# Softplus of a selective scan: three of its additions made on TensorE in PSUM, one VectorE instruction in place of three; rings of three and copies moved on ScalarE

## The diff under test

Softplus is written in the form dt = x/2 + |x/2| + ln(1 + e), with e = exp(-|x|). The projection is scaled by half (wdl times 0.5, once), so the PSUM bank holds x/2. ScalarE makes |x/2| into a buffer of its own, e = exp(-2 |x/2|), -1 - e, and ln(1 + e) directly from e. TensorE adds |x/2|, ln(1 + e) and e to the bank by three matmuls of 128x512 with the identity, and one VectorE instruction makes dt = ((-1 - e) + 1) + bank. The VectorE instruction stands behind the fourth scan of a step instead of the first. The first item of a chunk starts a step earlier, as do the xdbl projection and the turned C. The y copies, the xdbl copy and the C copy stand behind other decays on ScalarE. h and dBu have three buffers each and the scaled blocks twelve; GpSimd's product of a step is one instruction of six blocks, and TensorE adds all blocks of a step one step later.

```diff
-HALF = KT // 2
...
-DELTA_AT = {2 * k: k for k in range(KT)}
+DELTA_AT = {-1: 0, 2: 1, 4: 2, 6: 3, 8: 4, 10: 5}
...
-XDBL_AT, TURN_C_AT = {-3: 0}, {-2: 0}
+XDBL_AT, TURN_C_AT = {-4: 0}, {-3: 0}
 ABS_EXP_AT, LOG_AT, FINISH_AT, DU_AT = (later(DELTA_AT, steps) for steps in (0, 1, 2, 3))
...
-SC_RING = 8
+SC_RING = 12
+H_RING, DBU_RING = 3, 3
...
             def times_u(m, i):
                 pool.wait_ge(dt_ready, KT * m + i + 1)
                 pool.tensor_tensor(du[:, m % 2, i, :], dt[:, m % 2, i, :], u_of(m, i), ALU.mult).then_inc(du_ready, 1)
...
             def state(g):
...
-                b = bb[:, pair % 2, n % 2, :].unsqueeze(1).broadcast_to([128, HALF, T])
-                for half in range(2):
-                    ks = slice(half * HALF, (half + 1) * HALF)
-                    pool.wait_ge(du_ready, KT * c + (half + 1) * HALF)
-                    wait(pool, scanned, KT * (g - 2) + (half + 1) * HALF)
-                    pool.tensor_tensor(dbu[:, g % 2, ks, :], du[:, c % 2, ks, :], b, ALU.mult).then_inc(dBu_ready, 1)
+                b = bb[:, pair % 2, n % 2, :].unsqueeze(1).broadcast_to([128, KT, T])
+                pool.wait_ge(du_ready, KT * (c + 1))
+                wait(pool, scanned, KT * (g - DBU_RING + 1))
+                pool.tensor_tensor(dbu[:, g % DBU_RING, :, :], du[:, c % 2, :, :], b, ALU.mult).then_inc(dBu_ready, 1)
...
             def abs_of_delta(m, i):
-                item = KT * m + i
-                act.wait_ge(delta_psum, item + 1)
-                wait(act, softplus_head, item - 1)
-                act.activation(ee[:, i % 2, :], delta_bank(m, i)[:, :], ACT.Abs).then_inc(abs_done, 1)
+                act.wait_ge(delta_psum, KT * m + i + 1)
+                act.activation(ab[:, i % 2, :], delta_bank(m, i)[:, :], ACT.Abs).then_inc(abs_done, 1)
             def exp_of_abs(m, i):
                 act.wait_ge(abs_done, KT * m + i + 1)
-                act.activation(ee[:, i % 2, :], ee[:, i % 2, :], ACT.Exp, scale=-1.0).then_inc(exp_neg_done, 1)
-            def add_one(m, i):
-                item = KT * m + i
-                act.wait_ge(exp_neg_done, item + 1)
-                wait(act, softplus_rest, item - 1)
-                act.activation(ww[:, i % 2, :], ee[:, i % 2, :], ACT.Copy, bias=1.0).then_inc(one_plus_exp, 1)
+                act.activation(ee[:, i % 2, :], ab[:, i % 2, :], ACT.Exp, scale=-2.0).then_inc(exp_neg_done, 1)
+            def minus_one_plus_exp(m, i):
+                act.wait_ge(exp_neg_done, KT * m + i + 1)
+                act.activation(ww[:, i % 2, :], ee[:, i % 2, :], ACT.Copy, bias=-1.0, scale=-1.0).then_inc(one_plus_exp, 1)
             def log_of_sum(m, i):
-                item = KT * m + i
-                act.wait_ge(one_plus_exp, item + 1)
-                wait(act, dt_ready, item - 1)
-                act.activation(ll[:, i % 2, :], ww[:, i % 2, :], ACT.Ln).then_inc(ln_done, 1)
+                act.wait_ge(exp_neg_done, KT * m + i + 1)
+                act.activation(ll[:, i % 2, :], ee[:, i % 2, :], ACT.Ln, bias=one).then_inc(ln_done, 1)
...
                 for k in range(2, KT):
                     if is_state(g):
                         decay(g, k)
-                    if done is not None and k < 2 + PAIRS:
-                        copy_y(done, k - 2)
+                    if k == 2 and g % N == Y_OUT_AT + 1 and 0 < g // N <= NCH:
+                        copy_y(g // N - 1, 2)
                     if is_state(g - 1):
                         scale_block(g - 1, k - 2)
-                if made := piece(g + 1, XDBL_AT):
+                if is_state(g + 1):
+                    decay(g + 1, 0)
+                if done is not None:
+                    copy_y(done, 0)
+                if made := piece(g, XDBL_AT):
                     reverse_rest(made[0])
                 if made := piece(g - 1, XDBL_AT):
                     copy_xdbl(made[0])
                 if made := piece(g - 1, TURN_C_AT):
                     copy_c(made[0])
-                if is_state(g + 1):
-                    decay(g + 1, 0)
                 if made := piece(g, ABS_EXP_AT):
                     abs_of_delta(*made)
                 if made := piece(g, LOG_AT):
-                    add_one(*made)
+                    minus_one_plus_exp(*made)
                 if is_state(g + 1):
                     decay(g + 1, 1)
+                if done is not None:
+                    copy_y(done, 1)
                 if made := piece(g, ABS_EXP_AT):
                     exp_of_abs(*made)
                 if made := piece(g, LOG_AT):
...
+            dve.tensor_scalar(wdl[:, :], wdl[:, :], 0.5, None, ALU.mult)
...
-            def head_of_softplus(m, i):
-                dve.wait_ge(exp_neg_done, KT * m + i + 1)
-                delta = delta_bank(m, i)[:, :]
-                dve.scalar_tensor_tensor(delta, delta, 0.0, ee[:, i % 2, :], ALU.max, ALU.add).then_inc(softplus_head, 1)
-            def rest_of_softplus(m, i):
+            def finish_softplus(m, i):
                 item = KT * m + i
                 dve.wait_ge(one_plus_exp, item + 1)
-                dve.wait_ge(softplus_head, item + 1)
-                delta = delta_bank(m, i)[:, :]
-                dve.scalar_tensor_tensor(delta, ww[:, i % 2, :], -1.0, delta, ALU.add, ALU.subtract).then_inc(softplus_rest, 1)
-            def finish_softplus(m, i):
-                item = KT * m + i
-                dve.wait_ge(ln_done, item + 1)
-                dve.wait_ge(softplus_rest, item + 1)
+                dve.wait_ge(softplus_added, 3 * (item + 1))
                 wait(dve, decay_ready, KT * N * (m - 1))
                 wait(dve, du_ready, KT * (m - 1))
-                dve.tensor_tensor(dt[:, m % 2, i, :], ll[:, i % 2, :], delta_bank(m, i)[:, :], ALU.subtract) \
+                dve.scalar_tensor_tensor(dt[:, m % 2, i, :], ww[:, i % 2, :], 1.0, delta_bank(m, i)[:, :], ALU.add, ALU.add) \
                     .then_inc(dt_ready, 1)
             def scan(g, k):
                 n = g % N
                 dve.wait_ge(decay_ready, KT * g + k + 1)
-                dve.wait_ge(dBu_ready, 2 * g + k // HALF + 1)
+                dve.wait_ge(dBu_ready, g + 1)
                 if k == 0:
-                    wait(dve, h_turned, TB * (g - 1))
-                    wait(dve, carry_kept, g - 1)
-                dve.tensor_tensor_scan(h[:, g % 2, k, :], DA[k % 2][:, :], dbu[:, g % 2, k, :], carry[:, n, k:k + 1],
+                    wait(dve, h_turned, TB * (g - H_RING + 1))
+                    wait(dve, carry_kept, g - H_RING + 1)
+                dve.tensor_tensor_scan(h[:, g % H_RING, k, :], DA[k % 2][:, :], dbu[:, g % DBU_RING, k, :], carry[:, n, k:k + 1],
                                        ALU.mult, ALU.add).then_inc(scanned, 1)
             for g in STEPS:
-                if is_state(g):
-                    scan(g, 0)
-                if made := piece(g, FINISH_AT):
-                    finish_softplus(*made)
-                if is_state(g):
-                    scan(g, 1)
-                if made := piece(g, LOG_AT):
-                    head_of_softplus(*made)
-                if is_state(g):
-                    for k in range(2, KT):
+                for k in range(KT):
+                    if is_state(g):
                         scan(g, k)
-                if made := piece(g, LOG_AT):
-                    rest_of_softplus(*made)
+                    if k == 3 and (made := piece(g, FINISH_AT)):
+                        finish_softplus(*made)
             barrier(dve, 1)
...
+            def add_to_delta(m, i, made, part):
+                pe.wait_ge(made, KT * m + i + 1)
+                pe.matmul(delta_bank(m, i)[:, :], ident, part[:, i % 2, :], start=False, stop=True, skip_group_check=True) \
+                    .then_inc(softplus_added, 1)
...
                 if is_state(g - 1):
                     turn_h(g - 1, 0)
                     turn_h(g - 1, 1)
-                if is_state(g - 2):
-                    add_block(g - 2, 2)
-                    add_block(g - 2, 3)
-                if is_state(g - 1):
-                    turn_h(g - 1, 2)
-                    add_block(g - 1, 0)
-                    turn_h(g - 1, 3)
-                    add_block(g - 1, 1)
+                if made := piece(g, LOG_AT):
+                    add_to_delta(*made, abs_done, ab)
+                if made := piece(g, FINISH_AT):
+                    add_to_delta(*made, ln_done, ll)
+                for b in range(TB):
+                    if b >= 2 and is_state(g - 1):
+                        turn_h(g - 1, b)
+                    if is_state(g - 2):
+                        add_block(g - 2, b)
+                if made := piece(g, LOG_AT):
+                    add_to_delta(*made, exp_neg_done, ee)
```

More of the change, by code:

```diff
@@ L214, in vmamba_then_s6 @@
         assert at_taps + 2 * 9 * 128 <= ARENA
[L220 to L223, removed]
+        (dt, du, dbu, h, bb, ab, uu, ee, ww, ll, xd, ys, sc) = lay(0, [
```

(18 more changed lines are left out.)

## The program it belongs to

```python
x_dbl = xl @ W_x
dt_r, Bm, Cm = x_dbl[..., :6], x_dbl[..., 6:22], x_dbl[..., 22:]
delta = jax.nn.softplus(dt_r @ W_delta + b_delta)
def step(h, inps):
    u_t, dt, B_t, C_t = inps
    dA = jnp.exp(dt[:, :, None] * A)
    h = dA * h + (dt * u_t)[:, :, None] * B_t[:, None, :]
    y = jnp.einsum('bdn,bn->bd', h, C_t) + Dv * u_t
    return (h, y)
```

## The kernel as it stood

| | before |
| --- | --- |
| median of 3 runs | 3232.26 us |
| the profiled execution: its time, its span | 3222.12 us, 3220.3 us |
| first and last start of a scan of layer 0 (L1170) | 240.2 us, 2532.9 us |
| VectorE busy over the span | 2799.7 us (87%) |
| GpSimd busy | 2394.9 us (74%) |
| ScalarE busy | 2373.6 us (74%) |
| TensorE matmul busy | 2255.1 us (70%) |

### Its profile

The page is one execution under the profiler, slowest core; times in us unless marked ns, Lnnn a source line. Parts: engine busy times, 40 slices in busy tenths (PEclk is TensorE's granted clock), DMA queues, the critical chain, the costliest instruction groups (busy, mean ns, idle before and its releaser), DMA issues. The chain is left out here.

```text
span 3220.3 us, 41810 instructions; the slowest of 8 cores (3167.8 to 3220.3 us)
## 1 busy us (share of the span) xinstructions
PE 2255.1 (70%) x12536; PEld 1672.5 (52%) x12536; DVE 2799.7 (87%) x2608; ACT 2373.6 (74%) x3849; POOL 2394.9 (74%) x1158
## 2 busy tenths in 40 slices
PE   4966666766766767676676676776766699873269
PEld 1535555555555556565555565665555422331159
DVE  3959999999999999999999999999999664699634
ACT  1448888888888888888888888888888533378512
POOL 1329999999999999999999999998999554311340
PEclk6978999989999998989999989899989755685579
DMA  4140111111101111111122121110111593346430
GB/s 135 66 139 34 44 44 43 53 44 43 54 33 54 52 35 54 43 43 54 33 54 53 33 60 37 46 58 29 48 43 34 132 209 88 99 170 218 170 87 13
DMA packets 89471, 223.99 MB, mean 70 GB/s; under 512 B 14324, under 2 KB 20190, under 8 KB 88319
## 3 DMA queue, kind: packets, MB, share of 16 engines
q1 hardware_dynamic: 85024, 208.34, 21.7%
q0 software_dynamic: 4224, 12.98, 1.4%
HBM read 144.56 MB, written 76.71 MB: 69 GB/s over the span
## 5 line engine op out<-in xcount | busy, mean ns | idle before, releaser
L1170 DVE TENSOR_TENSOR_SCAN arena<-bank,carry,arena 128x512 f32<-128x512 f32 x1728 | 2071.1, 1261 | 34.8 <-ACT bank L899 34.4
L713 POOL TENSOR_TENSOR arena<-arena 128x1536 f32<-128x1536 f32 x576 | 1974.9, 3452 | 0.0
L1452 PE MATMUL bank<-cst,arena 128*128 128x128 f32 x10368 | 1444.3, 296 | 681.0 <-DVE arena L1170 444.1
L1452 PEld LDWEIGHTS bank<-cst,arena 128*128 128x128 f32 x10368 | 1270.7, 154 | 929.3 <-DVE arena L1170 758.9
L899 ACT ACTIVATE bank<-arena,aneg 128x512 f32<-128x512 f32 x1728 | 1195.2, 692 | 268.9 <-DVE arena L1170 265.2
L909 ACT ACTIVATE arena<-bank,cct 128x384 f32<-128x384 f32 x1152 | 650.7, 565 | 13.8 <-issue 7.4
L699 POOL COPY carry<-arena 128x6 f32<-128x6 f32 x288 | 55.5, 193 | 165.4 <-DVE arena L1170 164.1
L694 POOL TENSOR_TENSOR arena<-arena 128x512 f32<-128x512 f32 x108 | 137.6, 1274 | 46.7 <-DVE arena L1158 46.7
L1265 DVE TENSOR_TENSOR_SCAN arena<-arena 128x768 f32<-128x768 f32 x88 | 155.1, 1805 | 7.4 <-ACT arena L998 3.3
L1544 PE MATMUL bank<-arena 96*128 96x384 f32 x288 | 130.5, 616 | 33.5 <-DVE arena L1248 31.6
L1578 PE MATMUL bank<-y,w 128*128 128x384 f32 x576 | 113.5, 347 | 37.8 <-issue 37.8
(11 more groups left out here) (132 smaller groups left out, 1850.6 us busy)
## 6 DMA issues: line engine op xcount, KB each, us to landing
arena<-bc_d SPq DMA_DIRECT2D x144, 512.0 KB, 4.2
h_d<-arena SPq DMA_DIRECT2D x96, 384.0 KB, 2.4
arena<-u_d SPq DMA_DIRECT2D x54, 256.0 KB, 3.9
arena<-u_d SPq DMA_DIRECT2D x54, 128.0 KB, 4.1
z_d<-arena SPq DMA_DIRECT2D x18, 256.0 KB, 2.1
u_d<-arena SPq DMA_DIRECT2D x4, 1152.0 KB, 6.2
yf_d<-arena SPq DMA_DIRECT2D x18, 256.0 KB, 3.9
yb_d<-arena SPq DMA_DIRECT2D x18, 256.0 KB, 3.9
```

The costliest lines, as they stand in the source:

```text
L713: pool.tensor_tensor(dbu[:, g % 2, ks, :], du[:, c % 2, ks, :], b, ALU.mult).then_inc(dBu_ready, 1)
L1170: dve.tensor_tensor_scan(h[:, g % 2, k, :], DA[k % 2][:, :], dbu[:, g % 2, k, :], carry[:, n, k:k + 1], ALU.mult, ALU.add).then_inc(scanne ...
L1452: return pe.matmul(to, of, ident, start=first, stop=True, is_transpose=True, skip_group_check=True)
```

## Timing with the edit

Run time went down by 2.9%.

The changed kernel takes 3142.3 us (median of 4 runs, 3127.75 to 3146.32), the kernel before, timed on the same chips, 3230.15 us. The difference of the medians is 88 us. The ratio is 0.971, with a 95% interval from 0.9669 to 0.9751, which is 94 us (80 to 107). The ratio leaves out the profiled run, in which the cores of one die were slower at a lower clock, while the median holds it. The forecast was 3118 us, in a range of 3080 to 3175.

The account below looks back on a forecast made before the run. VectorE was taken to bound the layer-0 scan, with GpSimd the limit afterwards. 130 us saved, at most 1 us a chunk from moved copies, less 20 to 25 us for stalls, gave 110 to 115 us: 3118 us, range 3080 to 3175.

Parts of the forecast that it names:

- VectorE bounds the scan stage: Layer-0 scan before the change: two steps with one softplus item take 16.19 us, VectorE busy for 16.00 of them.
- two such steps would fall to 15.0 us: Layer-0 scan: VectorE's work would allow 14.7 us, but GpSimd limits at about 15.0, VectorE waiting some 0.3 for dBu.
- 1.2 us an item, with 108 items 130 us: Layer-0 scan: saving from taking two of three softplus instructions off VectorE, with GpSimd then the limit.
- 0.6 us for an addition on TensorE: TensorE gets three matmuls of 0.6 us an item, one of them between the transposes that ScalarE waits for.
- the moved copies may save at most 1 us a chunk: Around a chunk's start: the moved copies may save part of VectorE's idle time, at most 1 us a chunk.
- stalls between ScalarE and TensorE: ScalarE, with two decay banks, and TensorE, with an addition between transposes: 20 to 25 us taken off the gain.
- the strongest way to the other side: ScalarE's abs waits for a late projection, decays come late: two steps 16.7 us, 54 us more, 3286 us; slower 0.07.
- forecast gain of 110 to 115 us: Whole kernel: 130 us saved on items, possibly some from moved copies, less 20 to 25 us for stalls; faster 0.90.

## Afterwards

### Why the prediction was right on the gain, and what it missed

The kernel became faster because VectorE set the pace of the layer-0 scan, and two of its three instructions for each item of the softplus (one block of 128 channels of one chunk) were taken off it. With the three-instruction softplus put back into the changed kernel it takes 3231.9 us against 3220.36 us for the kernel before on the same chip (ratio 1.0028). With the new softplus alone in the kernel before it takes 3079.15 us (0.9572). The rest of the change together made it slower: the scan stage (from the first to the last scan of layer 0) of core 1 is 2142.2 us with the new softplus alone and 2186.3 us with the whole change.

Point by point:

- That VectorE bounds the scan stage, with 16.19 us for two steps with an item, was right. Taking 1.2 us an item off VectorE moved the end.
- That two such steps would fall to 15.0 us, with GpSimd as the limit and VectorE waiting 0.3 us for dBu, which it now wants whole, was right for this kernel: 14.82 and 15.09 us, with a wait of 0.29 us in the second. But what makes GpSimd the limit was named only in passing. It isn't its work alone: in the kernel with the new softplus alone each scan needs only its half of dBu, GpSimd has slightly more work, and the same two steps take 14.69 us. The wait for the whole product costs: with the reversed copy of u made early, going back to two products a step takes the scan stage of core 1 from 2158.8 to 2127.5 us and the ratio from 0.964 to 0.9507.
- The term "1.2 us an item, with 108 items 130 us" was mis-sized in its count. Six items belong to the first chunk and run before any scan, so 102 count. VectorE's busy time in the stage fell by 124.7 us, which is 1.22 us for each of the 102.
- The prediction put the longer chain of the first chunk at nothing. From the first projection to the first scan it took 25.5 us (215.78 to 241.29) before and 38.3 us (224.62 to 262.92) after, 12.8 us more. The prediction took 0.6 us for an addition on TensorE, which is the length of one of its two records (0.59 us); the three additions of an item take 3.06 us there from start to end, with nothing to hide them behind. Some 3 us of the 12.8 are the wait for the whole product: with the new softplus alone, where a scan waits for half a product, the chain took 35.1 us.
- The step that failed is "the moved copies may save at most 1 us a chunk". The new order on ScalarE puts the reversed copy of u into the same step as the TensorE projection that reads it. TensorE paused for some 2.8 us, ran the projection mostly at a granted clock of about 0.5, the transposes came late, and VectorE waited: in twelve of 16 chunks 2.8 to 3.2 us, and in the four where the clock stayed at 1.00 1.2 to 1.4 us, 40.5 us in all. With that copy one step earlier the kernel took 3102.84 us and its scan stage on core 1 was 27.5 us shorter. The remaining moves did help, by about as much as was said: with both the early reversed copy and two products a step the stage is 14.7 us shorter than with the new softplus alone and the copies at their old places (2127.5 against 2142.2 us), which is 0.9 us a chunk. These two kernels also differ in the rings, in the place of the first item and in the order of the additions into y, and no run tells those apart.
- For stalls between ScalarE and TensorE, one of them an addition between the transposes, 20 to 25 us were taken off. A larger stall came, but not from the additions. With the reversed copy early and the additions in place VectorE waits 24.2 us for decays in the whole stage, less than the 55 us that it waited for ScalarE in the kernel before. More than half of those 55 us (29.8) stood ahead of one of the instructions that were removed, and went with it.
- As the strongest way to the other side it was said that the next item's abs would wait for a late projection, at 54 us. It did not occur: no wait of ScalarE for that projection shows among the waits of the changed kernel's scan stage, where the kernel before had 20.2 us of them on core 1.

The sum by what was measured, core 1: 124.7 us less busy time of VectorE in the stage and 18.8 us more idle time make the stage 105.9 us shorter (2292.2 to 2186.3 us). Of the idle time, the waits ahead of the removed instruction are gone (30 us), and the waits of the scans for decays (63.6 us) and at "issue" (12.1 us) are larger than before. The first chunk gives back 12.8 us. That leaves 93 us, where the ratio shows 94 and the medians 88. The forecast gain of 110 to 115 us was too high by the longer first chain and by the late copy, which its deduction for stalls covered only in part. That the deduction covered any of it is luck, as it was made for another stall. The terms as written, 130 less 20 to 25, make 105 to 110 us; the rest can only be the moved copies, which cost time.

The Trainium skill, TensorE: Matmul & The Clock Gate, Part 1, states that the gate of TensorE's clock opens with activity and that 1.2 GHz is the state it falls back to. The trace agrees in that the clock was at 0.50 shortly behind the 2.81 us pause and at 1.00 before it; with the pause taken away the same three matmuls ran at 1.00, each pair of records in 1.02 us instead of 1.89. In four of the 16 chunks the clock stayed at 1.00 behind a pause of the same length.

What stays open: in the profiled execution of the changed kernel core 1 reached the softplus 8.8 us later than before and took 10.1 us longer behind the scan stage. With the rings back at two neither shows (216.1 us, and 682.6 us behind the stage against 681.3 before), so they don't belong to the change; what caused them was not followed up. The longer chain of the first chunk was read from the traces and not tried with another order.

### What to carry to other kernels

Take work off the engine that sets the pace, but look at everything that is moved along with it: here an operand that a second engine made at the end of the very step in which a third one read it cost some 30 us, about a third of what the change won. A larger instruction that saves its own engine a start takes from its reader the start on the first half; here, where the two engines have nearly the same work, that handover was worth 31 us of the scan stage and the starts 0.1 us a step. And when steady steps are priced by counts, subtract those that run before the pipeline is full, and price their chain by itself.

### What the runs showed of the hardware

A matmul of 128x512 float32 has two records of 0.59 us in the trace. At the full clock it took 1.02 us from the start of the first to the end of the second, and the next one started 0.86 us behind it (1315.26 to 1316.12 us in the xdbl projection of the kernel with the early copy). A pause of TensorE of 2.81 us was followed by 3.3 us at a granted clock of 0.50, which lengthened two matmuls of the projection from 1.02 to 1.89 us each. Of 16 such pauses of 2.6 to 3.1 us on one core twelve were followed by the low clock and four were not; the wait that reached VectorE was 2.8 to 3.2 us with it and 1.2 to 1.4 us without. GpSimd's product of 3072 elements took 6.72 us, two of 1536 took 3.45 each and 6.85 together, since they overlap, so the start that was saved is worth 0.13 us a step; the estimate was 0.1.
